# Key order in the QK matmul, V read in eight strided transfers, and two groups of reads at other places in the queue

### What is the reference?

```python
def attn(x, wq, wk, wv, wo, inv_freq):
    q = (x @ wq.T).reshape(b, s, H, HD)      # H = 16, HD = 128
    k = (x @ wk.T).reshape(b, s, H, HD)
    v = (x @ wv.T).reshape(b, s, H, HD)
    q = apply_rope(q, inv_freq)
    k = apply_rope(k, inv_freq)
    scores = einsum('bshd,bstd->bsht', q, k) / sqrt(HD)
    weights = softmax(scores, axis=-1)
    attn = einsum('bsht,bstd->bshd', weights, v)
    return attn.reshape(b, s, HIDDEN) @ wo.T

def ffn(x, ...):                             # HIDDEN = 2048, I = 8192
    g = einsum('bsh,ih->bsi', x, Wg)         # W = (byte - 128) * scale of the row
    u = einsum('bsh,ih->bsi', x, Wu)
    return einsum('bsi,hi->bsh', silu(g) * u, Wd)

x = x + attn(layernorm(x), ...)
x = x + ffn(layernorm(x), ...)
```

### What does the change do?

Four things change. The moving operand of the QK matmul reads the keys in the order (head, position in the group of 8) instead of (position, head); the mask and the partition order of the V tile follow. V is read back by eight transfers of 16 partitions each (partitions k, k + 8, ...) per tile instead of one of 128. The reads of the first two attention tiles are issued after the stores of piece 14 of K and Q instead of piece 9. The third chunk of h is read one step earlier in SyncE's queue, ahead of the stores of h that are issued in the loop's next step; for that two buffers move (`har[2]` and the upper half of `uq[2]`), and the very last store of h gets a semaphore of its own.

```diff
--- before.py
+++ after.py
@@ -187,6 +187,7 @@
         s_y1s = sem_n("s_y1s", 2)
         s_gu = sem_n("s_gu", 2)
         s_hst = sem_n("s_hst", 2)
+        s_hend = sem("s_hend")
         s_uq = sem_n("s_uq", 16)
         s_ar = sem_n("s_ar", 4)
         s_dsc = sem("s_dsc")
@@ -332,9 +333,10 @@
 
         uq_at = (R1 + 16384, R0, R1, R0 + 16384)
         uq = [[at(f"uq{i}{hh}", [128, 4096], U8,
-                  (R1 + 49152 if i == 0 and hh >= 2 else uq_at[i]) + 4096 * hh)
+                  ({0: R1 + 49152, 2: R1 + 24576}.get(i, uq_at[i]) if hh >= 2 else uq_at[i])
+                  + 4096 * hh)
                for hh in range(4)] for i in range(4)]
-        har_at = (R4 + 12288, R1 + 24576, R1 + 32768, R1 + 49152)
+        har_at = (R4 + 12288, R1 + 24576, R1 + 8192, R1 + 49152)
         har = [at(f"har{i}", [128, 4096], BF16, har_at[i]) for i in range(4)]
         wdb_at = (R4, R4 + 4096, R5, R5 + 4096)
         wdb = [at(f"wdb{i}", [128, 2048], BF16, wdb_at[i]) for i in range(4)]
@@ -470,10 +472,10 @@
             def load_v(i):
                 if i >= 2:
                     e.wait_ge(s_pv, 4 * (i - 1))
-                e.dma_start(out=vt[i % 2].ap().rearrange("p (r d) -> p r d", r=16),
-                            in_=bass.AP(tensor=vg_sc, offset=i * 128 * 2048,
-                                        ap=[[128, 128], [16384, 16], [1, 128]])).then_inc(
-                    s_av[i % 2], 16)
+                v3 = vg_sc.ap()[i].rearrange("(r k) (h d) -> k h r d", r=16, h=H)
+                for k in range(8):
+                    e.dma_start(out=vt[i % 2][k::8, :].rearrange("p (r d) -> p r d", r=16),
+                                in_=v3[k]).then_inc(s_av[i % 2], 16)
 
             for q in range(16):
                 dst, fq, b = (k_sc, q_sc)[q // 4 % 2], q % 4, q // 8
@@ -485,7 +487,7 @@
                                      fq * 512:(fq + 1) * 512].rearrange("i d f -> d i f"),
                         in_=stg[slot].ap().rearrange("d (i f) -> d i f", i=4)).then_inc(
                         s_stg[slot], 16)
-                if q == 9:
+                if q == 14:
                     e.wait_ge(s_kp, 7 * 16)
                     for i in range(2):
                         load_qk(i)
@@ -521,7 +523,8 @@
                     out=a_sc[b].ap()[:, pair // 4, :,
                                      pair % 4 * 512:(pair % 4 + 1) * 512].rearrange(
                         "m p s -> p m s"),
-                    in_=hx_tile(b, ku).ap().rearrange("p (m s) -> p m s", m=7)).then_inc(s_hst[b], 16)
+                    in_=hx_tile(b, ku).ap().rearrange("p (m s) -> p m s", m=7)).then_inc(
+                        s_hend if (b, ku) == (1, 31) else s_hst[b], 16)
 
             def load_bytes(quarter, hh, f):
                 e.dma_start(out=uq[quarter][hh][:],
@@ -532,7 +535,9 @@
                 m, c = j % 56 // 8, CHUNKS[j % 8]
                 if j < 8:
                     e.wait_ge(s_hst[0], 16 * (4 * c + 4))
-                    e.wait_ge(s_hst[1], 16 * (4 * c + 3 if c else 32))
+                    e.wait_ge(s_hst[1], 16 * (4 * c + 3))
+                    if c == 0:
+                        e.wait_ge(s_hend, 16)
                 for b in range(2):
                     e.dma_start(out=har[j % 4][:, b * 2048:(b + 1) * 2048],
                                 in_=a_sc[b].ap()[m, c]).then_inc(s_ar[j % 4], 16)
@@ -569,10 +574,10 @@
                     load_bytes(0, 1, 0)
                     e.wait_ge(s_p[0], 7 * (NU - 3) + 6)
                     load_h(1)
+                    e.wait_ge(s_p[0], 7 * (NU - 2))
+                    load_h(2)
                 if v == NU + 1:
-                    e.wait_ge(s_p[0], 7 * (NU - 2))
                     e.wait_ge(s_p[1], 7 * (NU - 3) + 3)
-                    load_h(2)
                     for hh in range(2, 4):
                         load_bytes(2, hh, 0)
                         load_bytes(0, hh, 0)
@@ -1178,7 +1183,7 @@
                         e.wait_ge(s_exp, n - 1)
                     e.matmul(bank(2 + n % 2), ident[:], mask[:], start=True, stop=False)
                     q3 = qt[a].ap().rearrange("p (c r) -> p r c", r=16)
-                    k4 = kt[a].ap().rearrange("p (h r k) -> p r k h", h=H, r=16)
+                    k4 = kt[a].ap().rearrange("p (h r k) -> p r h k", h=H, r=16)
                     for j in range(4):
                         r = (n % 4) * 4 + j
                         ins = e.matmul(bank(2 + n % 2)[:, j * 128:(j + 1) * 128],
@@ -1214,7 +1219,7 @@
                 if 0 <= q < NQ:
                     e.wait_ge(s_pte, q + 1)
                     if q % 4 == 0:
-                        e.wait_ge(s_av[(q // 4) % 2], 16 * (q // 8 + 1))
+                        e.wait_ge(s_av[(q // 4) % 2], 128 * (q // 8 + 1))
                     if q >= 1:
                         e.wait_ge(s_oev, q)
                     for j in range(4):
@@ -1499,7 +1504,8 @@
                         e.wait_ge(s_dm, (f * 7 + q) * 8 + tt + 1)
                         if f == 0:
                             e.wait_ge(s_h[1], 4 * 32)
-                            e.wait_ge(s_hst[1], 16 * 32)
+                            e.wait_ge(s_hst[1], 16 * 31)
+                            e.wait_ge(s_hend, 16)
                         elif q == 0:
                             e.wait_ge(s_o11, 8)
                         else:
@@ -1544,7 +1550,7 @@
             32, 128, 4096)
 
     tok = np.arange(128) % 8
-    same = tok[:, None] == np.tile(np.arange(128) // 16, 4)[None, :]
+    same = tok[:, None] == np.tile(tok, 4)[None, :]
     common = {
         "wv_t": rows(wv), "wk_t": heads(wk), "wq_t": heads(wq),
         "woT": np.ascontiguousarray(wo.T),
```

### What did one profiled run look like?

How to read it: one execution, slowest core, us unless ns; L and a number is a source line. 1 busy time by engine, 2 the same in 40 slices (tenths; PEclk the granted TensorE clock), 3 DMA queues, 4 the chain that set the end, 5 groups by cost and what they waited for, 6 DMA issues and landing times.

```text
span 3388.4 us, 50303 instructions; the slowest of 8 cores (3377.9 to 3388.4 us)
## 1 busy us (share of the span) xinstructions
PE 3303.2 (97%) x15936; PEld 1536.4 (45%) x15936; DVE 2048.8 (60%) x3226; ACT 1080.2 (32%) x1802; POOL 183.4 (5%) x188
## 2 busy tenths in 40 slices
PE   6999998999999999999999999999998999999998
PEld 3444443455554444444444444444443444444443
DVE  4205775666668777777777777777776125533255
ACT  5312332455554333333333333333331220010200
POOL 0001000000102000000000000000000011110131
PEclk9999998989999999999999999999999999999999
DMA  9457788565542434443444344434449666865565
GB/s 259 83 105 124 134 134 161 105 182 175 175 150 68 59 54 59 69 60 55 59 69 60 55 58 69 61 55 58 69 61 191 206 197 199 268 228 183 175 197 191
DMA packets 208914, 416.71 MB, mean 123 GB/s; under 512 B 46352, under 2 KB 128400, under 8 KB 202384
## 3 DMA queue, kind: packets, MB, share of 16 engines
q1 hardware_dynamic: 192528, 346.37, 43.2%
q0 software_dynamic: 13824, 50.34, 10.4%
q10 hardware_dynamic: 2304, 16.78, 1.2%
HBM read 346.32 MB, written 117.44 MB: 137 GB/s over the span
## 4 chain that ended last, share of the span: by engine, by line
PE 92%; DMA 3%; SPq 1%; DVE 1%; issue 1%; ACT 1%; POOL 0%; DVEq 0%; POOLq 0%; ACTq 0%
PE ps L1263 45%; PE ps L1291 21%; PE ps L1153 10%; PE ps L1209 6%; PE ps L1107 6%; PE ps L1184 1%; SPq L467 1%; DMA y1b<-y_sc 1%; DMA har<-a_sc 1%; DMA pw<-wv_t 1%; ACT xn L1315 0%; PE ps L1118 0%; PE ps L1163 0%; PE ps L1222 0%; PE ps L1194 0%
## 5 line engine op out<-in xcount | busy, mean ns | idle before, releaser
L1263 PE MATMUL ps<-x2q,ws 128*128 128x512 f16 x4096 | 907.6, 379 | 3.5 <-DVE yg L943 3.5
L1291 PE MATMUL ps<-wdb,har 128*128 128x512 bf16 x3584 | 778.6, 380 | 15.2 <-DMA har<-a_sc 9.0
L1263 PEld LDWEIGHTS ps<-x2q,ws 128*128 128x128 f16 x4096 | 401.0, 98 | 488.9 <-issue 7.5
L1291 PEld LDWEIGHTS ps<-wdb,har 128*128 128x128 bf16 x3584 | 351.6, 98 | 442.0 <-issue 22.3
L1263 PE MATMUL ps<-x2s,wq 128*128 128x512 f16 x2048 | 463.6, 379 | 0.0
L1464 ACT ACTIVATE m<-ps 128x512 f32<-128x512 f32 x256 | 152.6, 597 | 733.5 <-DVE hx L998 518.4
L1263 PEld LDWEIGHTS ps<-x2s,wq 128*128 128x128 f16 x2048 | 200.4, 98 | 241.6
L1153 PE MATMUL ps<-xnT,kws 128*128 128x512 bf16 x1152 | 262.2, 382 | 15.8 <-DVE kws L758 15.4
L1401 ACT ACTIVATE wq<-gu 128x1024 f16<-128x1024 uint8 x264 | 263.1, 1046 | 0.0
L847 DVE SCALAR_TENSOR_TENSOR wdb<-uq,uq 128x2048 bf16<-128x2048 uint8 x48 | 114.9, 2394 | 213.3 <-PE ps L1291 213.3
L1209 PE MATMUL ps<-wo,aT 128*128 128x512 bf16 x1024 | 233.4, 382 | 1.2 <-ACT aT L1427 1.2
(11 more groups left out here) (115 smaller groups left out, 2980.6 us busy)
## 6 DMA issues: line engine op xcount, KB each, us to landing
har<-a_sc SPq DMA_DIRECT2D x224, 512.0 KB, 4.8
a_sc<-hx SPq DMA_DIRECT2D x63, 896.0 KB, 16.9
gu<-gu_t SPq DMA_DIRECT2D x66, 512.0 KB, 4.2
xrow<-x_own SPq DMA_DIRECT2D x16, 1024.0 KB, 22.9
pw<-wk_t POOLq DMA_DIRECT2D x32, 512.0 KB, 10.7
pw<-wq_t POOLq DMA_DIRECT2D x32, 512.0 KB, 9.9
xr<-x_own SPq DMA_DIRECT2D x16, 1024.0 KB, 6.8
y_sc<-xr ACTq DMA_DIRECT2D x16, 1024.0 KB, 4.1
```

The lines of the kernel that those rows point to most:

```text
L1263: ins = e.matmul(gu_bank(kb, b, p), lhs[:, c * 128:(c + 1) * 128], x2[:, c * 512:(c + 1) * 512], start=(c == 0), stop=(c == 7))
L1291: ins = e.matmul(bank(tt), har[j % 4][:, (tt // 4) * 2048 + cc * 512 + (tt % 4) * 128: (tt // 4) * 2048 + cc * 512 + (tt % 4 + 1) * 128], ...
```

### What were the times without the change?

| what | value |
|---|---|
| time, median of 3 runs | 3385.74 us (3380.61 to 3909.21) |
| the profiled execution's own time | 3390.03 us |
| its span, slowest core (3) | 3388.4 us |
| spans of the 8 cores | 3377.9 to 3388.4 us |
| TensorE busy | 3303.2 us, 97% of the span |
| VectorE busy | 2048.8 us, 60% |
| ScalarE busy | 1080.2 us, 32% |
| TensorE's share of the chain that ended last | 92% |
| TensorE busy in attention, 700 to 1000 us | 299.26 of 300 us |
| VectorE busy there | 195.73 us |
| granted clock, 545 to 570 us and 570 to 600 us | 0.95, 0.76 |

### Faster or slower?

Change in run time: -1.3%.

The changed kernel takes 0.9869 of the time before, 95% interval 0.9836 to 0.9902: 1.3% or some 44 us less.

The account below looks back on a forecast made before the run. TensorE was taken as the limit nearly everywhere the change acts. Keys 29, first tiles 18 and h chunks 4, less 2 at attention's start, gave 49 us off 3385.7: about 3337 us, range 3320 to 3360.

Parts of the forecast that it names:

- The price of the strided keys: QK matmuls in attention: each gives back about 115 of 162 ns, query load staying exposed; 29 us, between 18 and 41.
- The loop stays bound by TensorE: Attention loop: TensorE remains the limit, since VectorE works 65% of it; no loss was charged for this.
- The stall from the early reads: K and Q projection: reading the first tiles after piece 14 removes TensorE's 15.4 us standstill and slow matmuls; minus 18 us.
- The charge of 2 us at the start of attention: Start of attention: the later first-tile reads have only some 20 us before it begins; costs 2 us.
- The h chunk: Fourth h chunk, landing 9.0 us too late: with 1 MB out of the crowd, 4 us of that come back.
- V in eight transfers: V reads per attention tile: eight transfers cost SyncE issue slots only, a tile having some 20 us; no time charged.

### Why the time came out as it did

The changed kernel is 1.3% faster (ratio 0.9869, interval 0.9836 to 0.9902): about 44 us of 3385.7. Forecast were 49 us and 3337 us; the executions compared took 3336.5 to 3343.6 us. The sum came out near by luck: two of its steps were wrong in opposite directions. The QK matmuls gave back 11 us more than forecast, and new waits of TensorE took about as much away again.

The main cause is the order of the keys in the moving operand of the QK matmul. With the old order put back alone in the changed kernel, the 256 QK matmuls hold TensorE for 67.0 instead of 27.0 us, and attention takes 346.6 instead of 318.4 us, which is 28.2 us. The second cause is the place where the first two attention tiles are read: moved alone in the kernel before, it shortened the K/Q stage from 406.7 to 388.7 us and the kernel to 3370.7 us (one execution), where the kernel before took 3386.2 to 3391.5 us beside it.

**The price of the strided keys: right cause, wrong size.** Forecast was that a QK matmul would give back 115 of its 162 ns, since its query weights stay strided and their load (145 ns against 100) would stay exposed. It gave back 157 ns (262 to 105), 40 us in all instead of 29. The load is as long as before (147 ns) but is hidden. In the changed kernel the four loads of a step span 0.48 us and begin with the mask matmul of 512 columns, 0.22 us ahead of the first QK matmul, and the four QK matmuls then follow each other every 60 ns. The Trainium skill, TensorE: Matmul & The Clock Gate, section Step-by-step: what each phase is for, says that TensorE reads the moving operand and the weights through two independent ports and can pull weight loads ahead of matmuls that are still running. The trace agrees with the second: the loads begin 0.22 us ahead of their matmuls, under the mask matmul.

**"The loop stays bound by TensorE": wrong.** This step failed. It put the waits inside the attention loop at nothing, since VectorE was busy for only 65% of the time. That share says nothing of latencies, and these showed: TensorE's waits in attention rose from 5.8 to 17.6 us on the mean core and took back 12 of the 40 us. The largest part is the wait before the output projection, for ScalarE's eviction of aT, which rose from 1.1 to 6.4 us; the wait for the keys of a tile rose by 4.1 us (below), and the rest is small pieces. Once per tile (16 times) the projection needs the eviction of the PV matmuls just ahead of it, and the time in between was filled by the mask, QK and transposes. QK was 0.86 us of that and is 0.24 us now. TensorE, core 3 of the changed kernel, the rows from PV to projection at such a step:

```profile
700.15 0.39 PE L1227 MATMUL ps<-pT,vt 128*128 128x128 bf16 x4
700.37 0.38 PE L1184 MATMUL ps<-mask,ident 128*128 128x512 bf16 x1
700.59 0.41 PE L1189 MATMUL ps<-kt,qt 128*128 128x128 bf16 x4
700.83 0.39 PE L1199 MATMUL ps<-ident,pb 128*128 128x128 bf16 x4
701.48 3.61 PE L1214 MATMUL ps<-wo,aT 128*128 128x512 bf16 x16 [0.26 <-ACT aT L1432]
```

The cover is what counts. In variants of the changed kernel that differ from it only in the order of the keys, with the mask and the rows of V that follow it, this shows: with keys in runs of 2, where QK takes 0.44 us, this wait is 1.7 us in all, with runs of 4 (0.25 us) it is 6.3, and with the old order (0.86 us) 1.2.

**The stall from the early reads: right.** Forecast 18 us, measured 18.0: 15.4 us of standing still and 16 matmuls that took 6.2 instead of 3.6 us. The path was the one forecast, from a read that holds SyncE's queue over late stores of K to TensorE: the stores queued behind the read came late, and ScalarE, which fills the buffers that they empty, waited for them. ScalarE in the kernel before, core 3:

```profile
575.21 0.63 ACT L1332 ACTIVATE stg<-km 128x512 bf16<-128x512 f32 x1 [27.40 <-DMA k_sc<-stg]
```

It was the place. In the changed kernel with the reads back at piece 9 the stall returned (11.4 to 16.2 us), though V came in eight small transfers; their issues held the queue for 33.9 us. At piece 14 even the single V transfer held it for 6.4 us only. That it is the weight traffic that makes the early place bad fits both, but was not tried by itself. In the kernel before, the granted clock from 570 to 600 us was 0.76, between its two levels of 1.2 and 2.4 GHz, after TensorE had stood still; in the changed kernel it is 1.00 there.

**The charge of 2 us at the start of attention: too small.** The first tiles came in time, but the keys of the third did not: the wait for them before the mask rose from 0.3 to 4.4 us, 4.1 of the 12 us above. Moving the reads alone made it 1.3 us, and with the old key order in the changed kernel it is 1.5. With the new order and the reads back at piece 9 it is about 3. So the other 3 us come from the faster QK matmuls, which reach the third tile sooner than its transfer lands. Core 3 issued those keys at 673.45 us and TensorE went on at 685.80. Issued from 652 us on, ahead of them or behind them, were two residual tiles of 1 MB, four pieces of wo, a weight tile and V. Which of them delayed the keys was not tried.

**The h chunk: 4 us forecast, about 3 seen, not settled.** In three profiles with the third chunk read at its old place the wait for the fourth chunk is 7.5 us in the mean, in five with the new place 4.2. The profile of the changed kernel happened to be the best of the five (2.0 us, down stage 794.1 us; the others 797.0 to 802.3), so its gain of 8.6 us in that stage must not be read as the chunk's worth, and a gain of nothing is not excluded.

**V in eight transfers: right, nothing.** Attention takes 346.6 us with them and the old key order, and 345.6 us with the single transfer and that order.

### What carries over to other kernels?

When a matmul is slow for its number of columns, look at the stride of its moving operand, and choose an order inside the tile that keeps at least four bf16 neighbours together; here the mask and the row order of V followed at no visible cost. A busy share of 65% on VectorE does not mean that a shortened step is all gain: list what was done under its cover, since such a latency can come out as a wait. Look for what is queued behind a read of many small pieces: here a read that held its queue for 40.2 us held the stores behind it too, and the same read later in the stage held it for 6.4 us.

### What did the runs show of the hardware?

A jump of 256 bytes in the moving bf16 operand cost about 1.7 ns, whether every column jumped (215 ns for 128 columns) or every second one (110 ns); with one jump in four columns the matmul was at 62 ns and with one in eight at 60. The Trainium skill, Advanced Engine Details and Errata, section SBUF Cachelines, gives lines of 16 bytes and says that at least two hits on a line are needed to absorb the latency of an access. For this moving operand two are not enough: with two neighbours per jump, so two hits on a line, the matmul still took 110 ns against 60, and with four 62.

How long a transfer in pieces of 256 bytes blocked the issuing queue depended on where in the kernel it stood. The same 512 KB held SyncE's queue for 40.2 us between 520 and 570 us of the kernel before, while GpSimd's queue was reading the projections' weights and wo, and for 6.4 us at 641 us in the same kernel with only these reads moved behind piece 14, where the last weights of the projections had been issued by 614 us. The share of busy DMA engines hardly tells the two apart (1.00 and 0.95), what they moved does (187 and 234 GB/s). That the weight stream makes this difference was not tried by itself. Cutting the transfer in eight did not help (33.9 us at piece 9).
